# Graph attention with two layers: the exponential-adjacency product on VectorE in every step, both ends of the program and the order tables changed

## The diff under test

The product of the exponentials with the adjacency (`alpha_exp`, its second half) goes to VectorE in all steps. VectorE sums the three hop biases in slot 2 of FIRST and no longer in the step before it; the first graph's mask bias is made in the step before. TensorE runs nine matmuls whose result nobody reads ahead of FIRST. In LAST the weighing has lag 5 and the second diffusion goes row tile by row tile over all four column tiles. All order tables are new; a part of them is shown.

```diff
 LAYER1_SIDE = [
...
-    (17, "edge_score", 0), (17, "alpha_exp", 0), (18, "edge_score", 1), (18, "edge_score", 2),
-    (18, "edge_score", 3), (18, "alpha_exp", 1), (19, "alpha_split", 0), (19, "alpha_split", 1),
-    (20, "alpha_exp", 2), (20, "alpha_exp", 3), (21, "alpha_split", 2), (22, "alpha_split", 3),
...
+    (17, "edge_score", 0), (17, "edge_score", 1), (17, "alpha_exp", 0), (17, "alpha_exp", 1),
+    (18, "edge_score", 2), (18, "edge_score", 3), (18, "alpha_split", 0), (19, "alpha_exp", 2),
+    (20, "alpha_exp", 3), (20, "alpha_split", 1), (21, "alpha_split", 2), (22, "alpha_split", 3),
...
 NEXT_JOBS = [
-    (27.75, "query", 0), (28.65, "key", 0)]
+    (28.65, "query", 0), (28.75, "key", 0)]
...
+LAST_WEIGH_LAG = 5
...
+BIAS_SLOT = 2
+AHEAD = 9
...
# TensorE, second diffusion in LAST
-                    split_ready(plan, s, "hop1_split", 0)
                     for i in range(NT):
-                        for j in (0, 1):
-                            diffuse_pair(banks[i], i, j, width, False)
-                    split_ready(plan, s, "hop1_split", 1)
-                    for i in range(NT):
-                        for j in (2, 3):
+                        for j in range(NT):
+                            if i == 0 and j % 2 == 0:
+                                split_ready(plan, s, "hop1_split", j // 2)
                             last = diffuse_pair(banks[i], i, j, width, j == NT - 1)
                         last.then_inc(job_done.sem, 1)
...
# TensorE, step
-                    if plan.unit(slot, WEIGH_LAG) and (slot - WEIGH_LAG) % NT == NT - 1:
-                        back, u = plan.unit(slot, WEIGH_LAG)
+                    lag = LAST_WEIGH_LAG if plan.last else WEIGH_LAG
+                    if plan.unit(slot, lag) and (slot - lag) % NT == NT - 1:
+                        back, u = plan.unit(slot, lag)
                         weigh(s, plan, back, u // (2 * NT), u // NT % 2)
...
             step(-1, BEFORE)
+            keep_clock(AHEAD)
             step(0, FIRST)
...
# VectorE, end of split_weights
+            def sum_biases():
+
                 dve.wait_ge(bk_loaded, 16)
                 nc.vector.tensor_tensor(bk_sum[:, :], raw_bk[:, 0, :], raw_bk[:, 1, :], ALU.add).then_inc(constants, 1)
                 dve.wait_ge(constants, BK_SUMMED - 1)
...
# VectorE, job
                 elif name == "alpha_exp":
-                    if plan.last:
-                        weights = edge[:, index, :]
-                        alpha_exp_written.wait(dve, s, index + 1)
-                        adj_loaded[index].wait(dve, s, 1, 16, back=1)
-                        nc.vector.tensor_tensor(weights, weights, adj_t[:, index, :], ALU.mult
-                                                ).then_inc(alpha_written.sem, 1)
+                    weights = edge[:, index, :]
+                    alpha_exp_written.wait(dve, s, index + 1)
+                    adj_loaded[index].wait(dve, s, 1, 16, back=1)
+                    nc.vector.tensor_tensor(weights, weights, adj_t[:, index, :], ALU.mult
+                                            ).then_inc(alpha_written.sem, 1)
...
# VectorE, step
                     if plan is BEFORE and slot == WEIGHTS_SLOT:
                         split_weights()
+                        mask_columns(0)
+                        mask_rows_of(0)
+                    if plan is FIRST and slot == BIAS_SLOT:
+                        sum_biases()
                     if plan.layer0:
-                        if slot == 0:
+                        if slot == 0 and plan is not FIRST:
...
# GpSimd, step
-                        elif name == "alpha_exp" and not plan.last:
-                            weights = edge[:, index, :]
-                            alpha_exp_written.wait(pool, s, index + 1)
-                            adj_loaded[index].wait(pool, s, 1, 16, back=1)
-                            nc.gpsimd.tensor_tensor(weights, weights, adj_t[:, index, :], ALU.mult
-                                                    ).then_inc(alpha_written.sem, 1)
```

More of the change, by code:

```diff
@@ L25 @@
 LAYER0_JOBS = [
-    (0.25, "value", 0), (0.5, "value", 1), (2, "value", 2), (4, "query", 1), (5, "value", 3), (6.5, "key", 1),
-    (8, "query", 2), (8.5, "key", 2), (20.5, "query", 3), (22.25, "key", 3)]
+    (0, "value", 0), (0.5, "value", 1), (2.5, "query", 1), (4.5, "value", 2), (4.5, "key", 1),
+    (6.25, "value", 3), (8.75, "query", 2), (8.75, "key", 2), (20.75, "query", 3), (22.5, "key", 3)]
 LAYER1_JOBS = [
[5 rows of a table removed]
[5 rows of a table added]
 NEXT_JOBS = [
-    (27.75, "query", 0), (28.65, "key", 0)]
+    (28.65, "query", 0), (28.75, "key", 0)]
@@ L39 @@
 LAYER0_SIDE = [
-    (0, "edge_exp", 2), (3, "edge_sum", 2), (4, "edge_mask", 2), (5, "edge_exp", 3), (5, "edge_mask", 3),
-    (6, "edge_sum", 3), (13, "keep_value", 0), (16, "head_split", 0), (23, "head_split", 1),
+    (0, "edge_mask", 2), (0, "edge_exp", 2), (1, "edge_sum", 2), (3, "edge_exp", 3), (4, "edge_sum", 3),
+    (6, "edge_mask", 3), (12, "keep_value", 0), (16, "head_split", 0), (23, "head_split", 1),
     (29, "head_split", 2)]
 NEXT_SIDE = [
-    (23, "x_split", 0), (24, "x_split", 1), (27, "edge_sum", 0), (28, "edge_exp", 0), (28, "edge_sum", 1),
+    (22, "edge_sum", 0), (23, "x_split", 0), (24, "x_split", 1), (28, "edge_sum", 1), (28, "edge_exp", 0),
@@ L45 @@
     (30, "edge_exp", 1), (30, "edge_mask", 0), (31, "edge_mask", 1)]
 LAYER1_SIDE = [
-    (5, "head_split", 3), (7, "stats0", 0), (7, "stats0", 1), (8, "moments0", 0), (10, "normalize0", 0),
-    (17, "edge_score", 0), (17, "alpha_exp", 0), (18, "edge_score", 1), (18, "edge_score", 2),
-    (18, "edge_score", 3), (18, "alpha_exp", 1), (19, "alpha_split", 0), (19, "alpha_split", 1),
-    (20, "alpha_exp", 2), (20, "alpha_exp", 3), (21, "alpha_split", 2), (22, "alpha_split", 3),
-    (25, "hop1_split", 0), (25, "hop1_split", 1), (28, "moments1", 0), (31, "normalize1", 0)]
+    (5, "head_split", 3), (7, "stats0", 0), (8, "stats0", 1), (8, "moments0", 0), (10, "normalize0", 0),
@@ L53 @@
+    (17, "edge_score", 0), (17, "edge_score", 1), (17, "alpha_exp", 0), (17, "alpha_exp", 1),
+    (18, "edge_score", 2), (18, "edge_score", 3), (18, "alpha_split", 0), (19, "alpha_exp", 2),
+    (20, "alpha_exp", 3), (20, "alpha_split", 1), (21, "alpha_split", 2), (22, "alpha_split", 3),
+    (25, "hop1_split", 0), (25, "hop1_split", 1), (27, "moments1", 0), (30, "normalize1", 0)]
 FIRST_JOBS = [
-    (0, "query", 1), (1, "value", 0), (2, "att_product", 0), (2.5, "value", 1), (2.75, "key", 1),
@@ L55 @@
-    (4, "value", 2), (6.5, "value", 3), (7.5, "query", 2), (9.25, "key", 2), (16.5, "query", 3), (20, "key", 3),
-    (26.25, "query", 0), (30.9, "key", 0)]
+    (0.75, "value", 0), (2, "att_product", 0), (3, "query", 1), (3, "key", 1), (5.75, "value", 1),
+    (7, "value", 2), (7.75, "value", 3), (10.75, "query", 2), (12.5, "key", 2), (17.5, "query", 3),
+    (18.5, "key", 3), (28.9, "query", 0), (30.65, "key", 0)]
 FIRST_SIDE = [
-    (1, "edge_exp", 2), (2, "edge_exp", 3), (3, "setup_hop12", 0), (3, "edge_mask", 2), (4, "setup_hop12", 1),
@@ L59 @@
[L59 to L63, removed]
-LAST_JOBS = [
[5 rows of a table removed]
-LAST_SIDE = [
[L73 to L77, removed]
+    (0, "edge_exp", 2), (0, "setup_hop12", 0), (0, "edge_mask", 2), (1, "edge_sum", 2), (2, "setup_out", 0),
@@ new lines @@
+    (2, "setup_hop12", 1), (3, "edge_sum", 3), (5, "setup_hop0", 0), (6, "edge_exp", 3), (7, "edge_mask", 3),
+    (8, "setup_out", 1), (9, "setup_hop0", 1), (10, "setup_out", 2), (13, "edge_sum", 0), (15, "head_split", 0),
+    (20, "setup_out", 3), (21, "head_split", 1), (25, "x_split", 0), (26, "x_split", 1), (28, "edge_exp", 0),
+    (29, "keep_value", 0), (30, "head_split", 2), (30, "edge_exp", 1), (31, "edge_sum", 1), (31, "edge_mask", 0),
+    (31, "edge_mask", 1)]
+LAST_JOBS = [
[5 rows of a table added]
+LAST_SIDE = [
+    (1, "head_half", 0), (6, "head_half", 1), (7, "stats0", 0), (9, "stats0", 1), (9, "moments0", 0),
+    (11, "normalize0", 0), (15, "edge_score", 0), (16, "edge_score", 1), (16, "edge_score", 2),
+    (18, "alpha_exp", 0), (18, "alpha_exp", 1), (18, "edge_score", 3), (18, "alpha_split", 0),
+    (21, "alpha_exp", 2), (23, "alpha_split", 1), (23, "alpha_split", 2), (23, "alpha_exp", 3),
+    (25, "alpha_split", 3), (25, "hop1_split", 0), (27, "hop1_split", 1), (31, "moments1", 0),
```

## The computation

```python
# layer 0: dense attention, 8 heads of 64, plus adjacency and exp(-adjacency)
attn = jax.nn.softmax(dots, axis=-1) * LA
attn = attn + LG * adj + LD * jnp.exp(-dist)          # dist is adj here
out = jnp.einsum('bhij,bhjd->bhid', attn, v)
x = _layernorm(x + (out @ W_out + b_out))
# layer 1: three hops of weighted diffusion
e = jax.nn.leaky_relu(sj[:, None, :] + si[:, :, None] + ab[0], negative_slope=0.2)
alpha_matrix = A * jnp.exp(e)
transition = alpha_matrix / (jnp.sum(alpha_matrix, axis=-1, keepdims=True) + 1e-12)
for k in range(3):
    H = H + Xk @ Wk[k] + bk[k]
    Xk = jnp.einsum('bij,bjd->bid', transition, Xk)
x = _layernorm(x + jax.nn.relu(H))
```

## Where the time went without the edit

| what | before |
|---|---|
| time, median of 3 | 1542.64 us |
| profiled execution | 1539.33 us, span 1537.6 us |
| TensorE busy | 1482.1 us (96%) |
| VectorE busy | 1275.4 us (83%) |
| ScalarE busy | 1081.0 us (70%) |
| GpSimd busy | 344.6 us (22%) |
| chain that ended last | PE 46%, DVE 23%, ACT 15%, issue 14% |

### Its profile

How to read it: one execution, slowest core, us unless ns; L and a number is a source line. 1 busy time by engine, 2 the same in 40 slices (tenths; PEclk the granted TensorE clock), 3 DMA queues, 4 the chain that set the end, 5 groups by cost and what they waited for, 6 DMA issues and landing times.

```text
span 1537.6 us, 29666 instructions
## 1 busy us (share of the span) xinstructions
PE 1482.1 (96%) x10120; PEld 1125.8 (73%) x10120; DVE 1275.4 (83%) x3876; ACT 1081.0 (70%) x2430; POOL 344.6 (22%) x322
## 2 busy tenths in 40 slices
PE   7889999999999999999999999999999999999986
PEld 5567777777777777777777777777777777777765
DVE  5977988889888897988889888897988889888854
ACT  4868667686667868677686667867677686667733
POOL 1013212131131313212131131313212131131301
PEclk9999999999999999999999999999999999999999
DMA  4211111110102111111110102111010110100100
GB/s 153 71 39 34 37 49 29 58 42 29 47 25 71 29 47 40 35 51 29 57 42 29 46 26 70 30 51 36 31 55 29 57 43 29 44 28 26 31 15 14
DMA packets 45204, 65.35 MB, mean 42 GB/s; under 512 B 3584, under 2 KB 23680, under 8 KB 45056
## 3 DMA queue, kind: packets, MB, share of 16 engines
q1 hardware_dynamic: 45056, 63.46, 13.6%
HBM read 55.06 MB, written 8.39 MB: 41 GB/s over the span
## 4 chain that ended last, share of the span: by engine, by line
PE 46%; DVE 23%; ACT 15%; issue 14%; DMA 1%; POOL 0%; SPq 0%; ACTq 0%; DVEq 0%; POOLq 0%
PE job_bank L511 9%; DVE probs L989 7%; PE turned_bank L706 7%; PE job_bank L513 7%; PE job_bank L512 7%; PE score_bank L696 7%; PE out_bank L732 6%; ACT probs L875 4%; ACT edge L835 3%; ACT turned L883 2%; ACT x L850 2%; DVE y L1096 2%; DVE y L1090 2%; DVE hop L1085 2%; DVE stats L1100 1%
## 5 line engine op out<-in xcount | busy, mean ns | idle before, releaser
L972 DVE CUSTOM_DVE_ANT_0 probs<-score_bank,column_bias,row_neg_scale 128x512 f32<-128x512 f32 x512 | 381.6, 745 | 101.4 <-issue 98.7
L875 ACT ACTIVATE probs<-probs,exp_bias 128x512 f32<-128x512 f32 x512 | 372.1, 727 | 122.9 <-DVE exp_bias L972 120.9
L883 ACT ACTIVATE turned<-turned_bank 128x512 f32<-128x512 f32 x512 | 306.3, 598 | 209.7 <-PE turned_bank L706 209.7
L989 DVE SCALAR_TENSOR_TENSOR probs<-probs,row_inv,edge_row 128x512 f32<-128x512 f32 x512 | 422.6, 826 | 0.0
L706 PE MATMUL turned_bank<-ident,probs 128*128 128x128 f32 x2048 | 287.4, 274 | 16.5 <-ACT turned L883 16.0
L706 PEld LDWEIGHTS turned_bank<-ident,probs 128*128 128x128 f32 x2048 | 237.7, 141 | 55.8 <-issue 21.9
L1173 POOL TENSOR_TENSOR edge_row<-edge_row,adj_row 128x512 f32<-128x512 f32 x64 | 85.0, 1329 | 572.1 <-ACT edge_row L827 572.1
L732 PE MATMUL out_bank<-turned,value 128*64 128x256 f32 x1536 | 187.0, 385 | 0.5 <-DVE head_lo L1007 0.5
L511 PE MATMUL job_bank<-hop_hi,edge_hi 128*128 128x258 f32 (+1 forms) x480 | 141.0, 294 | 5.9 <-DVE k_lo L1007 5.5
L732 PEld LDWEIGHTS out_bank<-turned,value 128*64 128x64 f32 x1536 | 101.6, 136 | 58.3 <-issue 15.8
L696 PE MATMUL score_bank<-k_hi,q_hi 64*128 64x512 f32 x512 | 127.9, 497 | 8.1 <-DVE k_lo L1007 5.2
(11 more groups left out here) (184 smaller groups left out, 3040.1 us busy)
## 6 DMA issues: line engine op xcount, KB each, us to landing
adj_row<-in_adj_dram SPq DMA_DIRECT2D x16, 1024.0 KB, 6.4
adj_t<-in_adj_t_dram SPq DMA_DIRECT2D x64, 256.0 KB, 2.6
x_turned<-in_x_t_dram SPq DMA_DIRECT2D x16, 512.0 KB, 4.5
mix<-in_x_dram SPq DMA_DIRECT2D x16, 512.0 KB, 3.8
out_dram<-y SPq DMA_DIRECT2D x15, 512.0 KB, 3.2
adj_t<-in_L_gnn_W_qkv_dram SPq DMA_DIRECT2D x2, 512.0 KB, 5.7
mask_in<-in_nodemask_dram SPq DMA_DIRECT2D x16, 64.0 KB, 3.6
edge<-in_L_gnn_W_qkv_dram SPq DMA_DIRECT2D x1, 512.0 KB, 7.7
```

What stands on the lines that cost most here:

```text
L875: nc.scalar.activation(half, half, ACT.Exp, bias=exp_bias[:, u % 2:u % 2 + 1], scale=-1.0, accum_out=row_sum[:, i:i + 1]).then_inc(exp_wri ...
L883: nc.scalar.activation(turned[:, u % 2, :, i * P:(i + 1) * P], turned_bank[u % 2][:, :].rearrange("p (j i) -> p j i", j=NT), ACT.Copy).the ...
L972: nc.vector.tensor_tensor_reduce(out=unit_probs(s, u), in0=unit_scores(s, u)[:, :], in1=column_bias[:, :], scale=row_neg_scale[:, i:i + 1] ...
L989: nc.vector.scalar_tensor_tensor(out=unit_probs(s - back, u), in0=unit_probs(s - back, u), scalar=row_inv[:, i:i + 1], in1=edge_row[:, til ...
```

## On the chip

The edit saved 1.0% of the run time.

The kernel after takes 1527.46 us, the median of six runs (1525.46 to 1529.32), beside 1542.8 us for the kernel before: a ratio of 0.990, interval 0.9888 to 0.9913, or 15.3 us. The profiled execution took 1525.89 us, with a span of 1524.2 us; between the two traces the span falls by 13.4 us. The profiled execution of the kernel before was 3.5 us faster than its median run and that of the kernel after 1.6 us, so the traces show 1.9 us less of the gain than the runs do.

A forecast was written before the change was run, and what follows sets the result against it. TensorE was taken to set the pace in the middle (busy 90.16 of 91.20 us), so the middle gained 0 and the gain lay at the ends: -2.5 - 1 + 1 - 1.5 - 2 = -6 us, near 1536.5 us, range 1529 to 1543.

The forecast's parts named there:

- The move itself should be worth about nothing.: Middle steps: four products per step cost VectorE about 3.4 us, in slots with room, so moving them gains about nothing.
- I put the middle at 0.: Middle steps: the new tables can win at most 1.04 us a step and lose as easily, so 0 was entered.
- The bound: Middle steps: new tables can win at most the 1.04 us that TensorE idles in a step.
- -2.5 us for the bias sum: Start: with the bias sum gone from ahead of them, the first scores come about 2.5 us earlier.
- -1 for the clock: Start: nine idle matmuls fill TensorE's gap and may save another 1 us of slow clock.
- +1 for the sum's return: Step FIRST: the bias sum returns there, costing perhaps 1 of its 2.3 us.
- -1.5 us for the shorter lag: End: the shorter lag puts a weighing into the 2.52 us wait for the turned tile, worth about 1.5 us.
- -2 us for the row order: End: second diffusion hands out its first row tile earlier, so VectorE's tail of four row tiles overlaps it, about 2 us.

## Review

### Why the prediction had the direction and missed the size

The forecast was 1536.5 us, 6 us less, from the two ends alone, with the middle at zero and a range of 1529 to 1543 us. The kernel took 1527.46 us, 15.3 us less (ratio 0.990, interval 0.9888 to 0.9913).

**Main cause.** The order tables won most of the time, and the forecast gave them nothing: it put the middle steps at 0 and had no term for the order of the first step. The first step's two tables alone, put into the kernel before, took 1535.6 us, 7.1 us less (ratio 0.9954, interval 0.9939 to 0.9969). The tables of the middle steps shorten each from 92.30 to 91.88 us, 5.45 us over 13 steps between the traces. That this is the tables' doing and not the product's: with the product put back on GpSimd the step stayed at 91.88 us, and with only the product moved it was 92.37 us and the kernel took 1542.31 us (ratio 0.9998, interval 0.9988 to 1.0007). The middle tables were not tried alone, nor those of the last step. The pieces as measured, with 2.7 us for the edits of the start and 1.5 us for the row order at the end, come to some 17 us and not 15.3; why they do not add up in full was not measured.

**"The move itself should be worth about nothing."** That was right. The move alone raised VectorE's work in a step from 78.71 to 82.15 us, the 3.4 us that had been forecast, without moving the end, with TensorE busy 91.3 us of the step.

**"I put the middle at 0."** This step failed. The bound was right: TensorE idled 1.04 us in a step, and the step became 0.42 us shorter. But the forecast called a win as likely as a loss and stopped, though the waits name what that idle time is: 0.49 us for a turned tile, 0.16 us for the normalized input, and 0.37 us for a key's low part that VectorE made late. The last was 374 ns before and 40 ns after, in the mean of seven steps. TensorE sets the pace, so such a wait is paid in every step: 0.42 us made 5.45 us over 13 steps, nearly as much as the whole forecast. The chain is this: ScalarE writes the high part of the last edge tile; GpSimd's subtraction starts 0.08 us later; VectorE's division, which starts while GpSimd works, ends 0.55 us after GpSimd's end; the key's low part follows in VectorE's queue; then TensorE may use the bank. Counted from the start of the weighing just ahead, ScalarE's copy ended 3.42 us on before, 3.09 us after, 3.10 us with the product back on GpSimd and 3.44 us with the product moved alone, and TensorE's wait was 374, 40, 56 and 382 ns in the mean. Which entry of the tables brings the copy forward was not tried.

**The first step, for which the forecast had no term.** This is the other step that failed. The first step has no layer 1, so TensorE does not fill it: from 34 to 90 us it idled 7.56 of 56 us while VectorE was busy 26.82 of 28 us from 34 to 62 us, having idled 6 of 14 us just before. There an order that brings VectorE's setup work forward moves the end. From the 1st to the 29th of the 512 transposed tiles, nearly the whole step, it took 63.25 us with TensorE idle 9.1 us before, and 59.23 us with 4.1 us idle both in the kernel after and with these tables alone. The clock adds to it: before, the granted clock was 0.88 from 90 to 104 us; with the new tables it was 1.00.

**The start: -2.5 us for the bias sum, -1 for the clock, +1 for the sum's return, so -2.5 in all.** The edits alone were about that: the kernel before with them took 1540.05 us (ratio 0.9977, interval 0.9968 to 0.9987), 2.7 us less by the medians and 3.5 us by the ratio; its trace was 3.36 us ahead at the first transposed tile and 1.75 us near the end of the second step. The first scores came 2.03 us earlier in the kernel after. The sum's return was put at 1 us and takes VectorE 0.83 us, against 2.35 us where it stood before, with GpSimd at work beside it. The clock's 1 us is not settled. With these edits alone the granted clock was 1.00 from 20 to 34 us, against 0.83 before, and fell later, to 0.94 from 62 to 90 us. In the kernel after it was 1.00 from 13 to 20 us, against 0.84 before, but 0.76 from 20 to 34 us: the slow stretch came later and did not go.

**The end: -1.5 us for the shorter lag, -2 us for the row order.** The row order was sized nearly right: alone it cut VectorE's tail from 7.11 to 5.37 us, and the kernel before with it took 1540.86 us (ratio 0.9988, interval 0.9979 to 0.9998). The shorter lag was not: with the lag back at 7 in the kernel after the time was 1526.98 us (ratio 0.9897, interval 0.9882 to 0.9912), the same. The weighing waits for a tile that is transposed late, and the transpositions now stand behind it in TensorE's queue: the 2.52 us wait that it was to fill became one of 3.70 us. In the traces the whole end, from the 507th of 512 transposed tiles on, took 64.64 us after and 64.32 us before. How much of the 15.3 us lies there cannot be settled from single traces, since the end of before took up to 1.9 us more in other executions.

**On the pages.** The Trainium skill, page "SBUF — State Buffer", section "Who interferes with whom", says that a VectorE instruction with two SBUF inputs contends with a GpSimd instruction that reads SBUF, and that the order of issue decides which of the two is blocked. The traces agree in that: before, after, and in the two kernels with the product's place exchanged, the division, of two SBUF inputs, ended 0.55 us after GpSimd's subtraction did (804.20 against 803.65 us before, 793.30 against 792.75 us after), although it had started 0.46 to 0.80 us behind it. They do not show that it stood still until GpSimd's end, since 0.55 us is less than the 0.73 us that a division takes undisturbed. By that rule an earlier start of GpSimd, and not less work on it, frees this division, and the two kernels with the product exchanged fit it.

### What to carry to other kernels

An engine that is 99% busy in a loop body (91.26 of 92.30 us here) still has a few named waits, and each is paid in every turn: list them, multiply by the turns, and ask of a change of order which of them it removes before calling it neutral. A prologue or first step in which the engine that sets the pace elsewhere is not full is another regime: there the order of side work on the other engines is on the path, and it was worth more here (7.1 us) than the edits made to the start itself (2.7 us). Where two engines hold each other up, ask when the neighbour starts beside the instruction that somebody waits for: here 0.33 us of an earlier start counted in the step, and four products more or less on the neighbour did not.

### What the runs showed of the hardware

- A VectorE instruction of two SBUF inputs that starts while a GpSimd one runs ends a fixed time after it: for the division beside the subtraction 0.55 us in all four kernels compared, for starts 0.46, 0.58, 0.78 and 0.80 us behind GpSimd's. In the whole trace before it held for all 62 divisions that began behind a GpSimd product or subtraction with more than 0.2 us of it left (546 to 553 ns). So the added time is that of a wait and not of a slower rate. The negated scores, of which one input is in PSUM, do not wait: in the trace of the kernel before they took 744 ns in the mean where they began while GpSimd worked and 745 ns where it did not run beside them, and the division 1084 and 731 ns.
- The granted clock at the two ends differs by execution as much as the edits there do. The end of before, from the 507th transposed tile on, took 64.3 us in the trace before and 65.6 to 66.2 us in the three other kernels that kept it unedited; in the one with the product moved alone (66.1 us) the granted clock in the stretch with the first diffusion was 0.86 against 1.00. Gains of 1 to 2 us at an end have to be read from the distance between two rows that the clock does not touch, or from several runs.
- Nine idle matmuls ahead of the first scores kept these at a granted clock of 1.00: the first pair took 0.50 or 0.51 us in the four traces with them and 0.79 or 0.80 us in the four without. In the kernel after the slow stretch still came, some 4 us later, after TensorE had waited 1.34 us (granted clock 0.64 from 20 to 27 us); with the start's edits alone it did not come there (1.00).
